# The attention's input norm in a four-stage kernel: statistics, root and shift made in the first stage instead of the second

## The chip, the cores and the metric

The kernel runs on one core of a Trainium2 chip. The metric is the time of one execution on the device in microseconds (us), from the first to the last instruction and what lies around them; smaller is better.

## What is computed

The input is 16 sequences of 512 rows with 128 numbers each. Four residual layers follow one another, and each one normalises its input first (mean and variance over the 128 numbers of a row):

```
x = x + mixer(norm(x))        # projections, softplus, a sum over a state of 16, per row
x = x + ffn(norm(x))          # 128 -> 512 -> 128, binarised weights, gelu
x = x + attention(norm(x))    # linear attention: q, k, v, running sum over rows of k*v, times q
x = x + experts(norm(x))      # 8 experts 128 -> 512 -> 512 -> 128, the best 2 of each row, gelu
norm(x) = (x - mean(x)) / sqrt(var(x) + 1e-5)
```

The change concerns the third of the four norms, the attention's.

## The kernel before

All 8192 rows stay in one tile, `xres`. The work is tiled by sequence: B = 16 items, each of T = 4 blocks of 128 rows. There is no scheduler: every engine has its own hand-written program, and the order on an engine is the order in which its calls are written. Engines meet through counting semaphores (`wait_ge`). `pipeline(engine, lead, tail, body, early)` writes `body(i, u)` out for the first `lead` steps, as a loop of two steps at a time for the middle, and written out again up to step B + `tail` - 1. `live(i)` is true where item i exists.

**First stage**, `mixer_ffn(i, u)` on each engine, one step for each i. A step works on several items at once: the mixer's norm of item i, the mixer of items i-1 and i-2, the FFN's norm of item i-2, the FFN of items i-3 and i-4. On VectorE (DVE) the order of a step is: `mixer_y` of item i-2 (L1424 once, which waits for the logarithm that ScalarE makes at L850; then L1427 four times), the normalising of item i into `xn` (L442, four), the statistics of items i+1 and i-2 (L400, eight), `mixer_z` (L1408, two), a dozen small instructions, the FFN's residual sum of item i-4 (L1460, which counts the semaphore `f_x`), the normalising of item i-2 (L442, four), and `ln_variance` (L426). GpSimd (POOL) adds the mixer's result to x (L684) and makes the roots of both norms by a power (`ln_power`, L435). ScalarE (ACT) copies the transposed rows out of PSUM (L823), makes the mixer's exp and log (L846 to L850, with a table load ahead of them, L843) and the gelu (L837). TensorE (PE) transposes (L1022) and multiplies (L1060, L1069, L1080). In step 16 (B) the attention's norm of item 0 is made in the same way.

**Second stage**, `attend_route(n, v)`: step n runs the attention of item i = n-1 beside the routing of the two items before it (r = i-2 and q = r-1; "routing" picks the experts of a row and scatters the rows to them in DRAM). Two norms are made here by one common chain of instructions, for stream 0 (the attention's input, item i+1) and stream 1 (the experts' input, item r): statistics (`ln_statistics`, L400; those of stream 0 are made a step ahead, L1655), `aggregate` on DVE (L1555, four a stream), `seeds` on ACT (log, exp, half and square, L883 to L890), `polish_start`, `polish` and `shifts` on DVE (a Newton step, L1566 to L1580, one instruction for both streams), then `normalise` on ACT (L896, four a stream), the transposes on PE (L1022) and the products q, k and v (L1114). The rest of the step on DVE is `query` (L1489, eight) and `query_sum` (L1498, four), the third outer product (L523), `mask_states` (L1481), the attention's residual sum (L1503) and the routing's small instructions. POOL makes the other three outer products (L523) and scatters rows (L711). PE makes the running sums (`running_sums`, L1161), `transpose_y` (L1129, L1130), `project` (L1138), `ranks` (L1176), `scores` (L1168) and `states` (L1149).

**Between the stages and after them.** ACT, DVE and PE wait for `f_x` of the last item ahead of the second stage. Then the experts run tile by tile to the end, bound by their own matmuls (L1249 to L1251). The last two items' routing norms are made during the first expert tiles by `tail_norm` and `tail_shift`: statistics (L400), aggregate (L1555), variance + eps (L1747) on DVE, a power on POOL (L731).

Of the kernel before, what the change touches and what calls it, by code (L numbers as in the profile page):

```python
# [38 lines left out]
def build(nc, x_in, W1, b1, W2, b2, W3, b3, fw1, fb1, fw2, fb2, Wq, Wk, Wv, Wc, Ltri,  # L39
# [26 lines left out]
    with ExitStack() as ctx:  # L66
# [50 lines left out]
        shift = sb("shift", [P, 2, T])  # L117
        aggr = sb("aggr", [P, 2, T, 2])
        logv = sb("logv", [P, 2, T])
        seed = sb("seed", [P, 2, T])  # L120
        nhalf = sb("nhalf", [P, 2, T])
# [128 lines left out]
        seedsq = spare[:, 448:456].rearrange("p (v t) -> p v t", t=T)  # L250
        resid = spare[:, 456:464].rearrange("p (v t) -> p v t", t=T)
        rstd_ps = spare[:, 464:472].rearrange("p (v t) -> p v t", t=T)
# [48 lines left out]
        ln_done = sem2("ln_done")  # L301
        ln_aggr = sem("ln_aggr")
# [334 lines left out]
        def _(pool):  # L637
# [53 lines left out]
            ln_power(pool, 0, 0)  # L691
            pipeline(pool, 4, 2, mixer_ffn, early=2)
# [36 lines left out]
            def tail_power(n):  # L729
                wait_apart(pool, consts, (t_veps, n + 1))  # L730
                pool.tensor_tensor(rstd[:, 1, :], veps[:, 1, :], neghalf[:, 1, :], ALU.pow).then_inc(t_rstd, 1)  # L731
# [88 lines left out]
        def _(act):  # L820
# [56 lines left out]
            def seeds(n, i, r):  # L877


                streams = [v for v, k in ((0, i), (1, r)) if live(k)]  # L880
                s = slice(streams[0], streams[-1] + 1)
                act.wait_ge(ln_aggr, n)
                act.activation(logv[:, s, :], aggr[:, s, :, 1], ACT.Ln, bias=eps[:, 0:1]).then_inc(ln_log, 1)  # L883
                act.wait_ge(ln_log, n)
                act.activation(seed[:, s, :], logv[:, s, :], ACT.Exp, scale=-0.5).then_inc(ln_seed, 1)
                act.wait_ge(ln_seed, n)
                act.activation(nhalf[:, s, :], seed[:, s, :], ACT.Copy, scale=-0.5)
                if live(n - 1):
                    act.wait_ge(k_state_masked, n)
                act.activation(seedsq[:, s, :], seed[:, s, :], ACT.Square).then_inc(ln_seeded, 1)  # L890
# [9 lines left out]
            def normalise_rows(step, r, u):  # L900
# [3 lines left out]
                normalise(step, 1, B + r, x_of(r), xrow[u])  # L904

            def attend_route(n, v):
                i, u = n - 1, 1 - v
                r = i - 2
                if (live(i + 1) or live(r)) and not opens(n):
                    seeds(n, i + 1, r)  # L910
                if live(r) and not live(i):
                    normalise_rows(n, r, u)
                if live(i - 1):
                    copy_yT(i - 1)
                if live(i + 1) and not opens(n):
                    normalise(n, 0, B + i + 1, x_of(i + 1), xn[1 - u])
                if live(r) and live(i):
                    normalise_rows(n, r, u)
# [77 lines left out]
            normalise_rows(B + 1, B - 2, 0)  # L996
# [3 lines left out]
            normalise_rows(B + 2, B - 1, 2)  # L1000
# [16 lines left out]
        def _(pe):  # L1017
# [124 lines left out]
            def states(i, u):  # L1142
# [3 lines left out]
                after(pe, ln_shift, i)  # L1146
# [198 lines left out]
        def _(dve):  # L1345
# [84 lines left out]

            def mixer_ffn(i, u):
# [42 lines left out]
            pipeline(dve, 4, 4, mixer_ffn, early=2)  # L1474
# [75 lines left out]
            def aggregate(*norms):  # L1550

                for v, n in norms:
                    wait_apart(dve, consts, (ln_stats[v], n + 1))
                    for t in range(T):
                        last = dve.bn_aggr(aggr[:, v, t, :], stats[v][:, t, :])  # L1555
                last.then_inc(ln_aggr, 1)

            def live_streams(i, r):
                streams = [v for v, k in ((0, i), (1, r)) if live(k)]
                return slice(streams[0], streams[-1] + 1)  # L1560

            def polish_start(n, i, r):

                s = live_streams(i, r)
                dve.wait_ge(ln_seeded, n)
                dve.scalar_tensor_tensor(resid[:, s, :], aggr[:, s, :, 1], EPS, seedsq[:, s, :], ALU.add, ALU.mult)\  # L1566
                    .then_inc(ln_resid, 1)

            def polish(n, i, r):

                s = live_streams(i, r)
                dve.wait_ge(ln_resid, n)
                dve.scalar_tensor_tensor(rstd_ps[:, s, :], resid[:, s, :], -3.0, nhalf[:, s, :], ALU.add, ALU.mult)
                dve.scalar_tensor_tensor(rstd[:, s, :], resid[:, s, :], -3.0, nhalf[:, s, :], ALU.add, ALU.mult)\
                    .then_inc(ln_polished, 1)

            def shifts(n, i, r):
                s = live_streams(i, r)
                dve.wait_ge(ln_polished, n)
                dve.scalar_tensor_tensor(shift[:, s, :], rstd_ps[:, s, :], -1.0, aggr[:, s, :, 0], ALU.mult, ALU.mult)\  # L1580
# [24 lines left out]
            def attend_route(n, v):  # L1605
# [4 lines left out]
                norms = (live(i + 1) or live(r)) and not opens(n)  # L1610
# [12 lines left out]
                if norms:  # L1623
                    polish_start(n, i + 1, r)
                if live(q):
                    places(q)
                if norms:
                    polish(n, i + 1, r)
                if live(i):
                    query(i, u, 0, 1)  # L1630
                if norms:
                    shifts(n, i + 1, r)
# [21 lines left out]
                if live(i + 2):  # L1654
                    ln_statistics(dve, 0, B + i + 2, x_of(i + 2), (f_x, B))  # L1655
# [86 lines left out]
            def tail_norm(n):  # L1742

                ln_statistics(dve, 1, 2 * B - 2 + n, x_of(B - 2 + n), (k_x, B - 1 + n))
                aggregate((1, 2 * B - 2 + n))
                dve.wait_ge(ln_aggr, B + 1 + n)
                dve.tensor_scalar(veps[:, 1, :], aggr[:, 1, :, 1], EPS, None, ALU.add).then_inc(t_veps, 1)  # L1747

            def tail_shift(n):
                dve.wait_ge(t_rstd, n + 1)  # L1750
                dve.scalar_tensor_tensor(shift[:, 1, :], rstd[:, 1, :], -1.0, aggr[:, 1, :, 0], ALU.mult, ALU.mult)\
# [82 lines left out]
```

## Time and profile before

| | |
|---|---|
| time, median of 3 runs | 1106.86 us (1105.52 to 1108.99) |
| the profiled execution: its own time | 1105.3 us |
| its span, first to last instruction | 1103.7 us |
| busy in the span | PE 1042.5, PE weight loads 903.5, DVE 856.2, ACT 557.1, POOL 564.4 us |
| mean granted TensorE clock | 0.978 of full speed |
| the chain that ended last, by engine | PE 79%, DVE 8%, ACT 4%, issue 3%, POOL 3%, DMA 2% |

The profile comes from one execution. An engine's busy time is the time in which it had an instruction in work; instructions overlap, so a busy time is no proof of a full engine. The chain that ended last is followed back from the last instruction, at each step to whatever released it. The first stage ends with the last L1460 at 199 us, the second runs to about 458 us, the experts fill the rest.

### The profile page before, as it was taken

To read this page: it belongs to the slowest core of one execution; us is meant where nothing else is said; L and a number is where in the kernel's file an instruction comes from. 1 tells how busy PE (TensorE), PEld (TensorE's weight loads), DVE (VectorE), ACT (ScalarE), POOL (GpSimd) and SP (SyncE) were. 2 spreads that over 40 slices of the span, in tenths; PEclk is the share of its full clock that TensorE was granted. 3 is DMA by queue.
4 is the path that set the end of the run, shared out by engine and by line. 5 is a ranking of instruction groups with operands and counts; after the bars stand their busy time and mean duration, and the time that the engine had idled before them with its cause. 6 is when DMAs were issued, how large, how long until landed. Compare 5 with 4: busy or idle time off the path is not lost.

```text
span 1103.7 us, 25600 instructions
## 1 busy us (share of the span) xinstructions
PE 1042.5 (94%) x7495; PEld 903.5 (82%) x7495; DVE 856.2 (78%) x2777; ACT 557.1 (50%) x1263; POOL 564.4 (51%) x623
## 2 busy tenths in 40 slices
PE   2699999999999999889899999999999999999994
PEld 1477776666666666689899999999999999999994
DVE  5799996699999999967567686776776776776663
ACT  2488887445545545444344454454544444544442
POOL 3233332447888887756544545445445444444343
PEclk8699999999999999899999999999999999999998
DMA  5100000001111111434332433324233323322221
GB/s 154 42 1 0 0 1 0 1 20 49 42 56 53 39 53 51 122 75 94 89 47 40 93 54 48 84 41 91 48 51 74 49 50 73 52 30 30 30 29 15
DMA packets 76434, 54.43 MB, mean 49 GB/s; under 512 B 7925, under 2 KB 70601, under 8 KB 76361
## 3 DMA queue, kind: packets, MB, share of 16 engines
q0 software_dynamic: 26176, 26.89, 14.3%
q1 hardware_dynamic: 50184, 26.66, 8.9%
q8 instruction: 34, 0.56, 0.2%
q14 instruction: 40, 0.32, 0.1%
HBM read 26.90 MB, written 26.62 MB: 48 GB/s over the span
## 4 chain that ended last, share of the span: by engine, by line
PE 79%; DVE 8%; ACT 4%; issue 3%; POOL 3%; DMA 2%; DVEq 0%; POOLq 0%; ACTq 0%; SPq 0%
PE ps L1249 11%; PE ps L1251 11%; PE ps L1250 11%; PE ps L1161 9%; PE ps L1114 4%; PE ps L1069 3%; PE ps L1241 3%; PE ps L1274 3%; PE ps L1243 3%; PE ps L1242 3%; PE ps L1276 3%; PE ps L1275 3%; PE ps L1149 2%; PE ps L1022 2%; PE ps L1230 1%
## 5 line engine op out<-in xcount | busy, mean ns | idle before, releaser
L1249 PE MATMUL ps<-g1h,wh 128*128 128x256 f32 x1072 | 314.4, 293 | 3.0 <-ACT region L963 2.2
L1251 PE MATMUL ps<-g1h,wl 128*128 128x256 f32 x1072 | 302.5, 282 | 0.0
L1250 PE MATMUL ps<-g1l,wh 128*128 128x256 f32 x1072 | 302.1, 282 | 0.0
L758 POOL DMA_INDIRECT out_dram<-region,ids_cur x134 | 212.7, 1588 | 150.2 <-DVE region L1694 111.8
L1249 PEld LDWEIGHTS ps<-g1h,wh 128*128 128x128 f32 x1072 | 202.4, 189 | 4.5 <-issue 2.4
L1250 PEld LDWEIGHTS ps<-g1l,wh 128*128 128x128 f32 x1072 | 202.9, 189 | 0.0
L1251 PEld LDWEIGHTS ps<-g1h,wl 128*128 128x128 f32 x1072 | 202.3, 189 | 0.0
L711 POOL DMA_INDIRECT dispatched<-xrow,idx x128 | 131.4, 1026 | 50.5 <-issue 31.8
L968 ACT ACTIVATE region<-ps,ebias 128x256 f32<-128x256 f32 x67 | 31.9, 476 | 240.9 <-PE ps L1276 240.9
L957 ACT ACTIVATE region<-ps,ebias 128x256 f32<-128x256 f32 x268 | 113.0, 475 | 70.1 <-PE ps L1243 69.6
L1161 PE MATMUL ps<-region,tri 128*128 128x512 f32 x256 | 122.0, 599 | 2.0 <-DVE region L1489 1.5
L1681 DVE TENSOR_TENSOR g2l<-region,g2h 128x256 fp32r<-128x256 f32 x268 | 115.2, 430 | 9.2
L1681 DVE TENSOR_TENSOR g1l<-region,g1h 128x256 fp32r<-128x256 f32 x268 | 114.0, 426 | 9.3
L963 ACT ACTIVATE region<-ps,ebias 128x256 f32<-128x256 f32 x268 | 105.2, 474 | 15.7 <-PE ps L1251 15.0
L523 POOL TENSOR_TENSOR region<-region 128x1024 f32<-128x1024 f32 x48 | 93.1, 1957 | 36.8 <-ACT region L867 36.1
L1679 DVE CAST g2h<-region 128x256 fp32r<-128x256 f32 x268 | 83.0, 310 | 17.0 <-ACT region L963 15.7
L1489 DVE TENSOR_TENSOR region<-ps,region 128x512 f32<-128x512 f32 x128 | 85.7, 682 | 6.9 <-PE ps L1161 6.8
L1674 DVE TENSOR_TENSOR xl<-ps,xh 128x256 fp32r<-128x256 f32 x67 | 28.5, 425 | 70.7 <-ACT xh L950 70.7
L1679 DVE CAST g1h<-region 128x256 fp32r<-128x256 f32 x268 | 77.5, 289 | 5.4 <-PE ps L1251 3.7
L1694 DVE COPY region<-ps 128x256 f32<-128x256 f32 x67 | 28.4, 424 | 68.1 <-PE ps L1282 63.4
L749 POOL COPY ids_cur<-ids_mid 128x2 int32<-128x2 int32 x67 | 13.7, 204 | 129.8 <-DMA out_dram<-region,ids_cur 129.7
L435 POOL TENSOR_TENSOR rstd<-veps,neghalf 128x4 f32<-128x4 f32 x33 | 36.1, 1095 | 85.5 <-DVE veps L426 85.5
(213 smaller groups left out, 2382.1 us busy)
## 6 DMA issues: line engine op xcount, KB each, us to landing
region<-dispatched SPq DMA_DIRECT2D x67, 132.0 KB
wraw<-in_L_ffn_W_dram POOLq DMA_DIRECT2D x24, 256.0 KB, 4.0
dispatched<-padrow SPq DMA_DIRECT2D x36, 132.0 KB
xres<-in_L_attn_x_dram SPq DMA_DIRECT2D x16, 256.0 KB, 2.9
out_dram<-xres SPq DMA_DIRECT2D x16, 256.0 KB, 2.4
wraw<-in_L_ffn_W_dram POOLq DMA_DIRECT2D x6, 512.0 KB, 4.2
out_dram<-region,ids_cur POOLq DMA_INDIRECT x134, 3.4
dispatched<-xrow,idx POOLq DMA_INDIRECT x128, 2.4
```

The costliest lines, as they stand in the source:

```text
L523: return engine.tensor_tensor(kv[KV_OF[t]].rearrange("p (h e d) -> p h e d", e=HD, d=HD), k4.to_broadcast([P, NH, HD, HD]), v4.to_broadcas ...
L711: pool.indirect_dma_start(out=xdisp, out_offset=bass.IndirectOffsetOnAxis(ap=idx[u][:, k, t:t + 1], axis=0), in_=xrow[u][:, t, :], in_offs ...
L758: pool.indirect_dma_start(out=out, out_offset=bass.IndirectOffsetOnAxis(ap=ids_cur[:, s:s + 1], axis=0), in_=yout[:, s, :], in_offset=None ...
L957: act.activation(g1f[:, c, :], l1_ps[c % 2][:, :], ACT.Gelu, bias=ebias[p][:, c:c + 1])\
L963: act.activation(g2f[:, c, :], l2_of(g, c), ACT.Gelu, bias=ebias[p][:, EC + c:EC + c + 1])\
L1161: pe.matmul(cum_ps[half][:, :], tri[:, :], kv[KV_OF[t]][:, half * HALF:half * HALF + HALF], start=True, stop=True).then_inc(k_cum, 1)
L1249: pe.matmul(bank, wh[p][:, at2:at2 + P], g1h[:, k, :], start=(k == 0), stop=False)
L1250: pe.matmul(bank, wh[p][:, at2:at2 + P], g1l[:, k, :], start=False, stop=False)
L1251: last = pe.matmul(bank, wl[p][:, at2:at2 + P], g1h[:, k, :], start=False, stop=(k == EC - 1))
L1489: dve.tensor_tensor(prod[t % 2][:, half * HALF:half * HALF + HALF].rearrange("p (h e d) -> p h e d", e=HD, d=HD), cum_ps[half][:, :].rearr ...
L1679: dve.tensor_copy(gh[:, c, :], gf[:, c, :]).then_inc(hi, 1)
L1681: dve.tensor_tensor(gl[:, c, :], gf[:, c, :], gh[:, c, :].bitcast(F32), ALU.subtract).then_inc(lo, 1)
```

## The change

DVE makes the attention's statistics in the first stage, right at the end of the step in which the item's residual sum was made: `attention_statistics(i - 4)`. POOL makes the root in the next step (`attention_power`, a power of minus one half), and DVE the shift at the end of that step (`attention_shift(i - 5)`). Root and shift of all 64 blocks are kept in two small tiles, `rstdk` and `shiftk`. In the second stage the common chain has only stream 1 left, its tiles lose the stream's dimension, and `normalise` on ACT reads the kept numbers; it waits for the shift of the last item. The stage-1 loops of DVE and POOL now write out six steps ahead of the loop and five behind the last item.

```diff
+        statsk = sb("statsk", [P, T, 6])
+        aggrk = [sb(f"aggrk{u}", [P, T, 2]) for u in range(2)]
+        vepsk = [sb(f"vepsk{u}", [P, T]) for u in range(2)]
+        rstdk = sb("rstdk", [P, B * T])
+        shiftk = sb("shiftk", [P, B * T])
...
         def _(pool):
...
+            def attention_power(m, u):
+                pool.wait_ge(k_veps, m + 1)
+                pool.tensor_tensor(rstdk[:, rows(m * T, T)], vepsk[u][:, :], neghalf[:, 0, :], ALU.pow)\
+                    .then_inc(k_rstd, 1)
+
             def mixer_ffn(i, u):
                 j = i - 2
+                if live(i - 5):
+                    attention_power(i - 5, 1 - u)
                 if live(j):
                     wait_apart(pool, consts, (a_y, j + 1))
...
-            pipeline(pool, 4, 2, mixer_ffn, early=2)
+            pipeline(pool, 6, 5, mixer_ffn, early=2)
...
         def _(act):
...
-            def normalise(step, v, n, x, dst, *free):
+            def normalise(i, dst):
 
-                wait_apart(act, consts, (ln_shift, step), (xT_done[v], n - 1), *free)
+                wait_apart(act, consts, (k_shift, B), (xT_done[0], B + i - 1))
                 for t in range(T):
-                    last = act.activation(dst[:, t, 0:D], x[:, t, :], ACT.Identity, bias=shift[:, v, t:t + 1],
-                                          scale=rstd[:, v, t:t + 1])
-                last.then_inc(ln_done[v], 1)
+                    last = act.activation(dst[:, t, 0:D], x_of(i)[:, t, :], ACT.Identity,
+                                          bias=shiftk[:, rows(i * T + t, 1)], scale=rstdk[:, rows(i * T + t, 1)])
+                last.then_inc(ln_done[0], 1)
...
             def attend_route(n, v):
...
-                if (live(i + 1) or live(r)) and not opens(n):
-                    seeds(n, i + 1, r)
+                if live(r):
+                    seeds(n, r)
...
         def _(pe):
...
             def states(i, u):
 
                 pe.wait_ge(k_qkv_copied, 5 * i + T - 1)
                 after(pe, k_state_masked, i)
-                after(pe, ln_shift, i)
+                after(pe, ln_shift, i - 2)
...
         def _(dve):
...
+            def attention_statistics(m, u):
+                wait_apart(dve, consts, (f_x, m + 1))
+                for t in range(T):
+                    last = dve.bn_stats(statsk[:, t, :], x_of(m)[:, t, :])
+                last.then_inc(k_stats, 1)
+                wait_apart(dve, consts, (k_stats, m + 1))
+                for t in range(T):
+                    last = dve.bn_aggr(aggrk[u][:, t, :], statsk[:, t, :])
+                last.then_inc(k_aggr, 1)
+                dve.wait_ge(k_aggr, m + 1)
+                dve.tensor_scalar(vepsk[u][:, :], aggrk[u][:, :, 1], EPS, None, ALU.add)\
+                    .then_inc(k_veps, 1)
+
+            def attention_shift(m, u):
+                dve.wait_ge(k_rstd, m + 1)
+                dve.scalar_tensor_tensor(shiftk[:, rows(m * T, T)], rstdk[:, rows(m * T, T)], -1.0,
+                                         aggrk[u][:, :, 0], ALU.mult, ALU.mult).then_inc(k_shift, 1)
...
                 if normed(i + 1):
                     ln_variance(dve, (0, i + 1))
+                if live(i - 4):
+                    attention_statistics(i - 4, u)
+                if live(i - 5):
+                    attention_shift(i - 5, 1 - u)
...
-            pipeline(dve, 4, 4, mixer_ffn, early=2)
+            pipeline(dve, 6, 5, mixer_ffn, early=2)
...
-                if norms:
-                    aggregate(*[(v, B + k) for v, k in ((0, i + 1), (1, r)) if live(k)])
+                    aggregate(r)
...
-                if live(i + 2):
-                    ln_statistics(dve, 0, B + i + 2, x_of(i + 2), (f_x, B))
```

Left out are the same edit in `seeds`, `polish_start`, `polish`, `shifts` and the two tail functions, which lose the stream's index and keep their instructions, half as wide.

On DVE, the end of a step in the first stage's loop and the beginning of the next one, before (names are output<-inputs; `region` holds the mixer's tiles):

```order
L1460 TENSOR_TENSOR xres<-xres,ps 128x512
L442 TENSOR_SCALAR region<-xres,nmean,rstd 128x128 [waits ln_rstd1,xT_done1]
L442 TENSOR_SCALAR region<-xres,nmean,rstd 128x128 x3
L426 TENSOR_TENSOR veps<-var,diffsq 128x4 [waits ln_moments0]
L1424 SCALAR_TENSOR_TENSOR region<-region 128x512 [waits a_s,a_ln]
```

and the same place now:

```order
L1499 TENSOR_TENSOR xres<-xres,ps 128x512
L454 TENSOR_SCALAR region<-xres,nmean,rstd 128x128 [waits ln_rstd1,xT_done1]
L454 TENSOR_SCALAR region<-xres,nmean,rstd 128x128 x3
L438 TENSOR_TENSOR veps<-var,diffsq 128x4 [waits ln_moments0]
L1455 BN_STATS statsk<-xres 128x6 [waits f_x,consts]
...
L1459 BN_AGGR aggrk<-statsk 128x2 [waits k_stats,consts]
L1459 BN_AGGR aggrk<-statsk 128x2 x3
L1462 TENSOR_SCALAR vepsk<-aggrk 128x4 [waits k_aggr]
...
L1467 SCALAR_TENSOR_TENSOR shiftk<-rstdk,aggrk 128x4
L1445 SCALAR_TENSOR_TENSOR region<-region 128x512 [waits a_s,a_ln]
```

Ten instructions now stand between the step's last instruction and the next step's first one (the lines in between that are left out are three more BN_STATS and register instructions).

On POOL, the end of the first stage and the first outer products of the second, before:

```order
L684 TENSOR_TENSOR xres<-xres,region 128x512 [waits a_y,consts]
L435 TENSOR_TENSOR rstd<-veps,neghalf 128x4 [waits ln_veps1]
L523 TENSOR_TENSOR region<-region 128x1024 [waits k_qkv_copied] x3
```

and now:

```order
L703 TENSOR_TENSOR xres<-xres,region 128x512 [waits a_y,consts]
L447 TENSOR_TENSOR rstd<-veps,neghalf 128x4 [waits ln_veps1]
L694 TENSOR_TENSOR rstdk<-vepsk,neghalf 128x4 [waits k_veps] x3
L535 TENSOR_TENSOR region<-region 128x1024 [waits k_qkv_copied] x3
```

The first outer products now stand behind the powers of the last three items.

## Rows read from the trace of the kernel before

**Rows 1.** Stretches: length; busy PE, PEld, DVE, ACT, POOL; granted clock; DMA.

```profile
64.50:171.90 107.40, 106.00 (x630) 78.91 (x631) 101.42 (x420) 91.21 (x121) 39.08 (x34) 1.00 0.00 0
240.00:420.00 180.00, 180.00 (x1017) 119.95 (x1016) 174.88 (x586) 90.48 (x234) 150.16 (x117) 1.00 0.15 48
```

**Rows 2.** Chain of waits, second stage: start us, us, what.

```profile
by line: PE ps L1161 41.5%; PE ps L1114 18.3%; PE ps L1149 12.5%; PE ps L1130 5.4%; PE ps L1168 4.9%; PE ps L1138 4.8%; PE ps L1022 4.7%; PE ps L1129 3.6%; PE ps L1119 3.5%; PE ps L1176 1.8%
...
279.51 1.72 PE ps L1161 x4
...
295.76 1.72 PE ps L1161 x4
```

**Rows 3.** Chain of waits, first stage.

```profile
98.21 1.55 DVE stats L400 x8
...
112.80 0.64 ACT region L850
```

**Rows 4.** DVE in order of time: start, us; in brackets idle before, released by.

```profile
54.90 0.69 DVE L1424 SCALAR_TENSOR_TENSOR region<-region 128x512 f32<-128x512 f32 x1 [3.14 <-ACT region L850]
...
103.56 0.69 DVE L1424 SCALAR_TENSOR_TENSOR region<-region 128x512 f32<-128x512 f32 x1
...
113.47 0.69 DVE L1424 SCALAR_TENSOR_TENSOR region<-region 128x512 f32<-128x512 f32 x1 [0.49 <-ACT region L850]
...
123.07 0.68 DVE L1424 SCALAR_TENSOR_TENSOR region<-region 128x512 f32<-128x512 f32 x1
...
181.44 0.69 DVE L1424 SCALAR_TENSOR_TENSOR region<-region 128x512 f32<-128x512 f32 x1 [0.97 <-ACT region L850]
```

**Rows 5.** L1424 in the whole span: count, first and last; idle before.

```profile
L1424 DVE SCALAR_TENSOR_TENSOR region<-region x16: 681/691/693, 33.1 to 181.4; 128x512 f32<-128x512 f32 x16
...
  ACT region L850: 7.1, 8
```

**Rows 6.** DVE and POOL, tail of the second stage, in order of time.

```profile
459.96 0.87 DVE L400 BATCH_NORM_STATS2 stats<-xres 128x6 f32<-128x128 f32 x4
...
460.93 0.38 DVE L1555 BATCH_NORM_AGGREGATE aggr<-stats 128x2 f32<-128x6 f32 x4
461.35 0.17 DVE L1747 TENSOR_SCALAR veps<-aggr 128x4 f32<-128x4 f32 x1
461.43 0.19 DVE L1534 TENSOR_TENSOR ps<-ps,carry 128x32 f32<-128x32 f32 x1
...
461.67 1.05 POOL L731 TENSOR_TENSOR rstd<-veps,neghalf 128x4 f32<-128x4 f32 x1 [0.95 <-DVE veps L1747]
```

**Rows 7.** DVE in one step of the second stage, in order of time.

```profile
291.52 0.86 DVE L400 BATCH_NORM_STATS2 stats<-xres 128x6 f32 x4
...
295.65 0.62 DVE L1555 BATCH_NORM_AGGREGATE aggr<-stats 128x2 f32<-128x6 f32 x8
```

**Rows 8.** First stage, powers on POOL and DVE beside them, in order of time.

```profile
103.72 1.39 POOL L435 TENSOR_TENSOR rstd<-veps,neghalf 128x4 f32<-128x4 f32 x1 [1.38 <-DVE veps L426]
...
104.28 1.14 DVE L1427 SCALAR_TENSOR_TENSOR region<-xn,region 128x128 f32<-128x128 f32 x4
...
113.05 1.01 POOL L435 TENSOR_TENSOR rstd<-veps,neghalf 128x4 f32<-128x4 f32 x1 [1.38 <-DVE veps L426]
```

**Rows 9.** Change of stage, all engines, in order of time.

```profile
195.14 0.69 DVE L1460 TENSOR_TENSOR xres<-xres,ps 128x512 f32<-128x512 f32 x1 [6.31 <-PE ps L1080]
...
198.93 0.69 DVE L1460 TENSOR_TENSOR xres<-xres,ps 128x512 f32<-128x512 f32 x1 [3.10 <-PE ps L1080]
...
200.22 5.77 POOL L523 TENSOR_TENSOR region<-region 128x1024 f32<-128x1024 f32 x3 [12.61 <-ACT region L867]
...
203.69 3.87 PE L1161 MATMUL ps<-region,tri 128*128 128x512 f32 x8
...
208.23 0.66 PE L1022 MATMUL ps<-ident,xn 128*128 128x128 f32 x4 [0.67 <-ACT xn L896]
```

**Rows 10.** Chain of waits, end of the second stage.

```profile
427.84 0.20 DVE ps L1534
```

More of the change, by code:

```diff
@@ L116, in build @@
         rstd = sb("rstd", [P, 2, T])
[L117 to L121, printed above, removed]
+        rstdr = sb("rstdr", [P, T])
+        shift = sb("shift", [P, T])
+        raggr = sb("raggr", [P, T, 2])
+        logv = sb("logv", [P, T])
+        seed = sb("seed", [P, T])
+        nhalf = sb("nhalf", [P, T])
+        statsk = sb("statsk", [P, T, 6])
[3 more added lines that the diff above has]
+        shiftk = sb("shiftk", [P, B * T])
         xres = sb("xres", [P, B * T, D])
@@ L301, in build @@
         ln_done = sem2("ln_done")
+        k_stats = sem("k_stats")
+        k_aggr = sem("k_aggr")
+        k_veps = sem("k_veps")
+        k_rstd = sem("k_rstd")
+        k_shift = sem("k_shift")
         ln_aggr = sem("ln_aggr")
@@ L875, in copy_yT, with seeds, normalise_rows @@
                 act.activation(yT, yT_ps[:, :], ACT.Copy).then_inc(k_yT_copied, 1)
[L877 to L887, printed above, removed]
+            def seeds(n, r):
+                act.wait_ge(ln_aggr, r + 1)
+                act.activation(logv[:, :], raggr[:, :, 1], ACT.Ln, bias=eps[:, 0:1]).then_inc(ln_log, 1)
+                act.wait_ge(ln_log, r + 1)
+                act.activation(seed[:, :], logv[:, :], ACT.Exp, scale=-0.5).then_inc(ln_seed, 1)
+                act.wait_ge(ln_seed, r + 1)
+                act.activation(nhalf[:, :], seed[:, :], ACT.Copy, scale=-0.5)
                 if live(n - 1):
                     act.wait_ge(k_state_masked, n)
[L890 to L894 removed]
+                act.activation(seedsq, seed[:, :], ACT.Square).then_inc(ln_seeded, 1)
+            def normalise(i, dst):
+                wait_apart(act, consts, (k_shift, B), (xT_done[0], B + i - 1))
                 for t in range(T):
[L896 to L900 removed]
+                    last = act.activation(dst[:, t, 0:D], x_of(i)[:, t, :], ACT.Identity,
+                                          bias=shiftk[:, rows(i * T + t, 1)], scale=rstdk[:, rows(i * T + t, 1)])
+                last.then_inc(ln_done[0], 1)
+            def normalise_rows(r, u):
                 if u < 2:
@@ L903, in normalise_rows @@
                 act.activation(xrow[u][:, :, D].bitcast(I32), ids[:, rows(r * T, T)], ACT.Copy)
-                normalise(step, 1, B + r, x_of(r), xrow[u])
+                wait_apart(act, consts, (ln_shift, r + 1), (xT_done[1], B + r - 1))
+                for t in range(T):
+                    last = act.activation(xrow[u][:, t, 0:D], x_of(r)[:, t, :], ACT.Identity, bias=shift[:, t:t + 1],
+                                          scale=rstdr[:, t:t + 1])
+                last.then_inc(ln_done[1], 1)
             def attend_route(n, v):
@@ L999, in _ @@
             gelu1(1, 0, (0, 1))
-            normalise_rows(B + 2, B - 1, 2)
+            normalise_rows(B - 1, 2)
             gelu2(0, 0)
@@ L1548, in row_numbers, with aggregate, polish_start, polish @@
                         .then_inc(r_idx, 1)
[L1550 to L1555, printed above, removed]
-                last.then_inc(ln_aggr, 1)
[L1558 to L1574, printed above, removed]
+            def aggregate(r):
+                wait_apart(dve, consts, (ln_stats[1], B + r + 1))
+                for t in range(T):
+                    last = dve.bn_aggr(raggr[:, t, :], stats[1][:, t, :])
+                last.then_inc(ln_aggr, 1)
+            def polish_start(r):
+                dve.wait_ge(ln_seeded, r + 1)
+                dve.scalar_tensor_tensor(resid, raggr[:, :, 1], EPS, seedsq, ALU.add, ALU.mult).then_inc(ln_resid, 1)
+            def polish(r):
+                dve.wait_ge(ln_resid, r + 1)
+                dve.scalar_tensor_tensor(rstd_ps, resid, -3.0, nhalf[:, :], ALU.add, ALU.mult)
+                dve.scalar_tensor_tensor(rstdr[:, :], resid, -3.0, nhalf[:, :], ALU.add, ALU.mult)\
                     .then_inc(ln_polished, 1)
[L1577 to L1580, printed above, removed]
+            def shifts(r):
+                dve.wait_ge(ln_polished, r + 1)
+                dve.scalar_tensor_tensor(shift[:, :], rstd_ps, -1.0, raggr[:, :, 0], ALU.mult, ALU.mult)\
                     .then_inc(ln_shift, 1)
```

38 lines of the change are left out of this document (19 added, 19 removed).

## The prediction

> **What bounds the kernel now.** I looked first at the stretches. In the second stage PE is busy in all of 180 us and DVE in 174.88 of them; in the first stage's steady part PE is busy in 106.00 of 107.40 us and DVE in 101.42, at the full granted clock in both [rows 1]. Busy times can't say which of two nearly full engines sets the pace, so the chain of waits decides. In the second stage it lies on PE alone, instruction behind instruction: the shares by line hold no other engine and no "issue", and one step is 295.76 - 279.51 = 16.25 us of PE work [rows 2]. Nothing that another engine does sooner shortens such a step.
>
> The first stage looks different: the chain crosses from DVE's statistics over PE to ACT's logarithm and back to DVE [rows 3]. DVE in order of time shows how close these are. L1424, the first instruction of a step, starts at 103.56, 113.47 and 123.07 us. Two steps are 19.51 us, and in one of the two DVE waited 0.49 us for ACT's logarithm; in the other it waited for nothing [rows 4]. DVE's own work is thus (19.51 - 0.49) / 2 = 9.51 us a step, and ACT is later than that by 0.49 us in every second step. In the first stage DVE sets the pace, with next to no slack; the reader is to see that the waits are much smaller than what the change puts there.
>
> **The cost of the inserted work.** The change puts ten DVE instructions between a step's last instruction and the next step's L1424. The kernel has this sequence once already, at the tail of the second stage: four statistics from 459.96, four aggregates from 460.93, variance + eps at 461.35, the next instruction at 461.43 [rows 6]. So the statistics, two waits for DVE's own results and the sum take 461.43 - 459.96 = 1.47 us. The shift is one more small instruction, 461.43 - 461.35 = 0.08 us, and its wait is for a root made a step earlier. Together **1.55 us a step**. Without any wait for own results it would be 4 x 1.55 / 8 = 0.78 us for the statistics [rows 3], 4 x 0.62 / 8 = 0.31 us for the aggregates [rows 7] and 2 x 0.08 us: 1.25 us, the lower bound. The wait behind the statistics costs (460.93 - 459.96) - 0.78 = 0.19 us. Three more like it, for the register work of the loop, would make 1.55 + 0.57 = 2.12 us, the upper bound. I take 1.55, as it is the same sequence on the same tiles' shapes.
>
> How often it is paid: L1424 runs 16 times, in steps 2 to 17 [rows 5]. Steps 4 to 16 insert ahead of the L1424 of steps 5 to 17, so 13 times. What DVE waited there is absorbed first. L1424 waited 8 times for ACT, 7.1 us in all [rows 5]: 3.14 us in step 4, ahead of anything inserted, 0.97 us in step 17, and six times 0.49 us [rows 4]. ACT's logarithm does not move with the insertion, since it hangs on `mixer_z` of the step before it. Twelve insertions cost 12 x 1.55 - 6 x 0.49 = 15.7 us, and the one ahead of step 17 costs 1.55 - 0.97 = 0.6 us. Together **+16.2 us**.
>
> The statistics of the last three items cost nothing on DVE: DVE idled 6.31 and 3.10 us ahead of the last two L1460 [rows 9], and each insertion is 1.55 us. Those of the last item take the place of the statistics and aggregates of stream 0 that DVE made at that moment before. Without that cover they would cost 1.55 us each.
>
> **POOL's new power.** It costs about 1.05 us [rows 6] once a step. POOL idles 1.38 us ahead of one power alone [rows 8], and the new one starts 0.32 us after its input (461.67 - 461.35, rows 6). That is about when L1424 starts, so it ends some 1.3 us into the 0.69 us of L1424 and 1.14 us of L1427 [rows 4, 8], before POOL's next work, the mixer's sum, is due. So nothing on POOL is late. If it were, the FFN's statistics would be late next.
>
> **The change of stage.** Two things move. ACT's normalising of item 1 no longer waits for the Newton chain; before, the transposes behind it started on PE at 208.23 us, 0.67 us late [rows 9]. Against that, POOL's first outer product stands behind the power of the last item, and ACT, PE and DVE all wait for outer products in the end. The last residual sum ends at 198.93 + 0.69 = 199.62 us [rows 9]; 1.39 us to the start of variance + eps, 0.32 us to the power and 1.05 us for it [rows 6], with 0.1 us of start-up, give 202.5 us instead of 200.22. Three products take 5.77 us [rows 9], so the first ends at 204.4 and the second at 206.35 us. PE's first running sums start at 204.4 instead of 203.69; its second ones wait for the second product, take 1.72 us as four instructions do [rows 2], and the transposes begin at about 208.1 instead of 208.23 us. The two cancel: **0**, with -1.0 us if POOL's delay is not felt and +2.3 us if it is felt in full.
>
> **What leaves the second stage.** Four statistics and four aggregates on DVE in each of 15 items, 0.78 + 0.31 = 1.09 us a step [rows 3, 7], half the width of the small Newton instructions, and a wait ahead of ACT's normalising. As the step is PE's from end to end, all of it goes into idle time: **0**. In the stage's last steps the chain does reach DVE, but it enters behind PE's ranks at L1534 [rows 10], and what follows there is the routing's and the queries' work, which stays. `aggregate`, earlier in that step, lies ahead of PE's work, not behind it: 0.
>
> **Sum.** 16.2 + 0 + 0 = +16.2 us on the profiled execution's 1105.3 us, 1121.5 us. That execution lies 1.6 us under the median of the runs, 1106.86 us, so I expect 1123.1 us from a measurement.
>
> **Rivals.** First, *the second stage is DVE's after all*. For it: DVE is busy in 97% of the stretch [rows 1]. If PE had 1.09 us or more of hidden idle time in each step, the removed work would come back in full: 15 x 1.09 = 16.4 us, and the sum would be 1106.86 + 16.2 - 16.4 = 1106.7 us, no change. Against it: there is no wait on the chain at all [rows 2]. The Trainium skill, "Perfetto Trace Analysis", section "Identifying the Most-Contended Engine", reads busy time for VectorE but not for TensorE, where it takes the weight loads' share instead; those are busy in 119.95 of 180 us here, so by that rule this rival would be the forecast. I hold that the chain is nearer to the question than either share. Chance 0.06.
>
> Second, *POOL's power blocks DVE*. It would run beside L1424 and L1427; if either had to wait for it in full, 13 steps would cost another 1.05 us each, 13.7 us, and the time would be 1136.8 us. Against it: a power that began at 103.72, 0.16 us after L1424 [rows 4, 8], took 1.39 us where one that began at 113.05 took 1.01, and L1427 ran in 1.14 us beside the longer one. POOL was stretched, DVE was not. The Trainium skill, "SBUF — State Buffer", section "Who interferes with whom", says that GpSimd and a VectorE instruction with two inputs in SBUF exclude each other on a shared port, whichever starts first holding it for its whole instruction. The first half of that agrees with the 1.39 us; a DVE instruction held back by a power is not seen here. Chance 0.06.
>
> Third, *a new wait replaces the old one at the change of stage*: POOL's delay of 2.3 us is felt in full, as the running sums feed DVE's queries and those feed the next sums. 1123.1 + 2.3 = 1125.4 us. Against it are the waits of PE in that stretch (0.67 us ahead of the transposes alone, rows 9). Chance 0.12.
>
> **How the numbers follow.** The forecast has 0.76. With 1.25 us a step the first stage costs 12 x 1.25 - 2.94 + 0.28 = 12.3 us, with 2.12 us it costs 25.4 - 2.94 + 1.15 = 23.6 us. With the opening's -1.0 at the low end that is 1118.2 us, and 1130.5 us at the high end. The runs before spread over 3.5 us, so the low end is put at 1116; 1131 holds the opening rival too. Outside stay the other two rivals and a little of the forecast, less than 0.2. Within 0.3% (3.3 us, about what a measurement of this kernel can tell from no change) falls most of the first rival; faster by more would need that rival and a cheaper first stage: 0.03. Same 0.04, slower 0.93.
>
> **What would show it.** Right: the steps of the first stage grow from 9.75 to about 11.1 us, L1445 (the old L1424) no longer waits for ACT, the insertion from its first statistic to the next L1445 takes 1.5 to 1.6 us, the second stage keeps 16.25 us a step with DVE's busy time down by about 1 us in each, and the transposes that open it stand 8 to 9 us behind the last residual sum as before. Wrong: waits for POOL or ACT in the first stage, a step of the second stage under 16 us, L1445 or L1448 longer than 0.69 and 1.14 us, or a granted clock under 1.00 in the first stage, where PE would now idle more.

## The result, and the profile after

The changed kernel takes 1123.64 us (median of 4 runs, 1121.57 to 1125.00) against 1106.19 us for the kernel before beside it: a ratio of 1.0162, 95% interval 1.0142 to 1.0182, so 17.45 us slower. The forecast was 1123.1 us. The profiled execution took 1123.53 us with a span of 1121.2 us.

The stretches of the changed kernel, with the columns of [rows 1]:

```profile
64.50:184.00 119.50, 106.88 (x610) 75.29 (x609) 113.60 (x509) 90.28 (x118) 49.77 (x43) 1.00 0.00 0
250.00:430.00 180.00, 180.00 (x1022) 120.26 (x1021) 167.16 (x497) 89.09 (x234) 143.70 (x112) 1.00 0.14 46
```

In the first stage PE fell from nearly always busy [rows 1] to 106.88 of 119.50 us: it now waits for DVE (12.8 us ahead of its transposes for DVE's normalising, where 1.9 us stood before). In the second stage DVE lost 7.7 us of work in 180 us (174.88 to 167.16), and PE is as full as it was. The chain of waits of one step there:

```profile
by line: PE ps L1182 45.9%; PE ps L1135 16.5%; PE ps L1170 9.5%; PE ps L1151 6.1%; PE ps L1159 5.5%; PE ps L1043 5.4%; PE ps L1189 4.9%; PE ps L1150 4.1%; PE ps L1140 2.7%; PE ps L1197 2.0%
...
280.80 1.72 PE ps L1182 x4
...
297.06 0.43 PE ps L1182
```

A step is 297.06 - 280.80 = 16.26 us, against 16.25 [rows 2], and again no engine but PE is on it. What left DVE there went into idle time.

DVE in order of time, from one insertion to the next:

```profile
54.85 0.69 DVE L1445 SCALAR_TENSOR_TENSOR region<-region 128x512 f32<-128x512 f32 x1 [3.09 <-ACT region L869]
...
108.80 0.87 DVE L1455 BATCH_NORM_STATS2 statsk<-xres 128x6 f32 x4
109.77 0.38 DVE L1459 BATCH_NORM_AGGREGATE aggrk<-statsk 128x2 f32<-128x6 f32 x4
110.18 0.17 DVE L1462 TENSOR_SCALAR vepsk<-aggrk 128x4 f32<-128x4 f32 x1
110.33 0.16 DVE L1467 SCALAR_TENSOR_TENSOR shiftk<-rstdk,aggrk 128x4 f32 x1
110.44 0.69 DVE L1445 SCALAR_TENSOR_TENSOR region<-region 128x512 f32<-128x512 f32 x1
...
119.78 0.86 DVE L1455 BATCH_NORM_STATS2 statsk<-xres 128x6 f32 x4
...
121.89 0.69 DVE L1445 SCALAR_TENSOR_TENSOR region<-region 128x512 f32<-128x512 f32 x1 [0.45 <-issue]
...
133.06 0.69 DVE L1445 SCALAR_TENSOR_TENSOR region<-region 128x512 f32<-128x512 f32 x1
...
198.47 0.68 DVE L1445 SCALAR_TENSOR_TENSOR region<-region 128x512 f32<-128x512 f32 x1
```

Two steps are 133.06 - 110.44 = 22.62 us against 19.51 [rows 4]. One insertion takes 110.44 - 108.80 = 1.64 us; the next takes 121.89 - 119.78 = 2.11 us, of which 0.45 us is "issue", idle time without a waiting partner. It is found at the loop's turns alone, three times, and L1445 no longer waits for ACT but in step 4, as its row by line shows beside [rows 5]:

```profile
L1445 DVE SCALAR_TENSOR_TENSOR region<-region x16: 681/692/694, 33.1 to 198.5; 128x512 f32<-128x512 f32 x16
...
  ACT region L869: 3.1, 1
  issue: 1.4, 3
```

The change of stage, DVE, POOL and PE in order of time, beside [rows 9]:

```profile
215.94 0.69 DVE L1499 TENSOR_TENSOR xres<-xres,ps 128x512 f32<-128x512 f32 x1 [1.37 <-PE ps L1101]
...
219.35 5.77 POOL L535 TENSOR_TENSOR region<-region 128x1024 f32<-128x1024 f32 x3
...
219.41 1.90 DVE L1467 SCALAR_TENSOR_TENSOR shiftk<-rstdk,aggrk 128x4 f32<-128x4 f32 x1 [1.06 <-POOL rstdk L694]
...
221.35 3.96 PE L1182 MATMUL ps<-region,tri 128*128 128x512 f32 x8 [0.48 <-POOL region L535]
...
225.14 0.60 PE L1043 MATMUL ps<-ident,xn 128*128 128x128 f32 x4
...
243.84 0.68 DVE L1546 TENSOR_TENSOR xres<-xres,ps 128x512 f32<-128x512 f32 x1
```

The transposes stand 225.14 - 215.94 = 9.20 us behind the start of the last residual sum (9.30 before, rows 9) and 8.51 us behind its end, as forecast. But the first running sums stand 5.41 us behind it (4.76 before), and the last shift (the median of all sixteen is 0.16 us) took 1.90 us beside POOL's outer product.

Two parts of a run move by themselves: between the profiles of all kernels here the start of step 4 lies from 52.59 to 55.32 us, and the time from the last added projection to the span's end from 639.4 to 643.9 us (without the run that changes the routing). So the table measures between these, from the profiles: A, two steps of the loop, from L1445's start in step 10 to that in step 12; B, from its start in step 4 to the last residual sum; C, from there to the first added projection, L1546; D, from step 4 to the last of these. Lines are the changed kernel's; their counterparts stand for them. Each of these comes from one profile, but where the opening of the second stage is the same C agrees within 0.02 us (changed, e4 and e6; e5 and e7; e8 and e9; e11 and e12), so differences of 0.2 us in C can be read.

| kernel | median us | ratio to before (95%) | A | B | C | D |
|---|---|---|---|---|---|---|
| before | 1106.19 | | 19.51 | 144.03 | 27.23 | 408.69 |
| changed | 1123.64 | 1.0162 (1.0142 to 1.0182) | 22.61 | 161.09 | 27.90 | 426.50 |
| e1 without stage-1 work | 1113.74 | 1.0070 (1.0044 to 1.0097) | 19.51 | 143.52 | 27.15 | 407.73 |
| e2 before + stage-1 work | 1125.43 | 1.0175 (1.0144 to 1.0206) | 22.62 | 161.07 | 28.39 | 426.53 |
| e3 power twice | 1124.57 | 1.0168 (1.0138 to 1.0198) | 22.65 | 162.38 | 28.88 | 428.96 |
| e4 spread | 1116.14 | 1.0085 (1.0056 to 1.0113) | 21.35 | 154.04 | 27.90 | 419.23 |
| e5 POOL waits | 1123.93 | 1.0167 (1.0139 to 1.0194) | 22.60 | 161.02 | 28.20 | 426.31 |
| e6 written out | 1121.58 | 1.0142 (1.0112 to 1.0172) | 21.83 | 158.26 | 27.89 | 423.49 |
| e7 = e4 + e5 | 1115.80 | 1.0091 (1.0063 to 1.0119) | 21.34 | 154.05 | 28.19 | 419.69 |
| e8 outer product first | 1121.79 | 1.0141 (1.0111 to 1.0170) | 22.61 | 161.07 | 27.72 | 426.29 |
| e9 = e4 + e6 + e8 | 1116.33 | 1.0096 (1.0066 to 1.0127) | 20.92 | 152.44 | 27.74 | 417.57 |
| e10 before, written out | 1104.50 | 0.9997 (0.9983 to 1.0011) | 19.26 | 142.72 | 27.23 | 407.00 |
| e11 = e8 + second product waits | 1122.71 | 1.0154 (1.0135 to 1.0174) | 22.60 | 161.07 | 27.15 | 425.42 |
| e12 = e9 + second product waits | 1113.74 | 1.0072 (1.0051 to 1.0094) | 20.90 | 152.40 | 27.15 | 416.92 |

Of the change's 17.81 us in D, 17.06 lie in B, 0.67 in C, and 0.08 in all the rest of the second stage.

### The profile page after: what moved, and what is told of

Read it like the earlier page. It is cut to its first block, busy times and chain, and to the rows that moved or that the text cites. A ratio compares the mean times of both kernels' runs of the same rounds, so it can differ in the third digit from the quotient of the medians.

```text
span 1121.2 us, 25656 instructions
## 1 busy us (share of the span) xinstructions
PE 1045.3 (93%) x7495; PEld 901.8 (80%) x7495; DVE 867.5 (77%) x2809; ACT 556.9 (50%) x1255; POOL 582.4 (52%) x639
## 4 chain that ended last, share of the span: by engine, by line
PE 73%; DVE 15%; issue 4%; POOL 4%; DMA 2%; ACT 1%; DVEq 1%; POOLq 0%; ACTq 0%; SPq 0%
PE ps L1270 11%; PE ps L1272 11%; PE ps L1271 11%; PE ps L1182 9%; PE ps L1135 3%; PE ps L1295 3%; PE ps L1262 3%; PE ps L1297 3%; PE ps L1296 3%; PE ps L1264 3%; PE ps L1263 3%; DVE stats L412 2%; PE ps L1170 2%; PE ps L1043 1%; PE ps L1151 1%
## 5 line engine op out<-in xcount | busy, mean ns | idle before, releaser
L842 ACT ACTIVATE xnT<-ps 128x512 f32<-128x512 f32 x64 | 38.0, 593 | 82.5 <-PE ps L1043 82.1
```

## Experiments

**Take the stage-1 work out of the changed kernel (e1).**

```diff
-                if live(i - 4):
-                    attention_statistics(i - 4, u)
-                if live(i - 5):
-                    attention_shift(i - 5, 1 - u)
...
-                if live(i - 5):
-                    attention_power(i - 5, 1 - u)
...
+            pool.memset(rstdk[:, :], 1.0)
+            pool.memset(shiftk[:, :], 0.0)
...
-                wait_apart(act, consts, (k_shift, B), (xT_done[0], B + i - 1))
+                wait_apart(act, consts, (f_x, B), (xT_done[0], B + i - 1))
```

> The changed kernel without the stage-1 work: attention's statistics, aggregates, power and shift are left out (13 insertions in the saturated steps and the last three items'); the reciprocal root is a constant 1 and the shift a constant 0, so attention's input is not normalised, the routing falls out otherwise, and the experts may take another time. Stage 2 is as in the changed kernel, without attention's part of the norm chain. My theory (stage 2 is bound by TensorE, the whole loss is stage 1's DVE): the last residual sum back at 199 us, the change of stage as before (transposes at 208.1 to 208.3), 16.25 us a step in stage 2, ranks of the last items at 427.5, in all 1104 to 1108 us, that is the kernel before, no faster. Rival 1 (stage 2 is bound by DVE, the change pays 16 x 1.09 us there): 1087 to 1091 us. A third reading (the loss comes from something else of the change, as the longer written-out parts of DVE and POOL): stays above 1112.

The stages came as my theory has them: A is 19.51 us again, and D 407.73, 0.96 us under the kernel before. DVE is rid of all of this norm in both stages, and the second gives nothing for it. The total, 1113.74, missed the expected range and is one that the third reading allows. D speaks against that reading, and the row of busy times says where the rest lies: PE issued 7571 matmuls, 76 more than the changed kernel, as the other routing gives the experts more to do, and from the last projection to the end it took 1114.8 - 463.05 = 651.8 us instead of the 640.1 of before.

```profile
PE 1052.9 (94%) x7571; PEld 914.3 (82%) x7571; DVE 849.7 (76%) x2667; ACT 559.2 (50%) x1265; POOL 568.2 (51%) x630
```

**Add it to the kernel before (e2).** The functions of the diff ahead of the prediction, into tiles that nobody reads:

```diff
+                if live(i - 4):
+                    attention_statistics(i - 4, u)
+                if live(i - 5):
+                    attention_shift(i - 5, 1 - u)
```

> The kernel before with the stage-1 work added and its result not used: statistics, aggregates, power and shift of attention's norm are made in stage 1 as in the changed kernel, and stage 2 still makes its own. My theory: the same stage 1 as the changed kernel (two steps in 22.6 us, last residual sum at 216), stage 2 unchanged at 16.25 a step, so 1106.2 + 17 = 1123 (1121.5 to 1125). Rival 1 (stage 2 bound by DVE, so the changed kernel owes 17 us to its stage 2): 1138 to 1142 us. If a part of the loss sits in the change of stage (the shared stretch of POOL and DVE), 0.7 us less than the changed kernel, as here no shift follows the last statistics into the first outer product's reach in any other way than there.

D is 426.53 us, the changed kernel's within 0.03, although its second stage still makes its own statistics. So that work is free where it was, and the first rival (about 1140 us) falls, although the median, 1125.43 us, lies 0.4 us over the expected range. C did not come shorter, as the last sentence has it, but 0.49 us longer, for a cause that was not traced.

**POOL's power twice (e3).**

```diff
                 pool.wait_ge(k_veps, m + 1)
+                pool.tensor_tensor(rstdk2[:, rows(m * T, T)], vepsk[u][:, :], neghalf[:, 0, :], ALU.pow)
```

> The changed kernel with POOL's attention power made twice (the first into a tile of its own). My theory: POOL has idle time ahead of each x-sum and DVE's next reader of it is 1.3 us away, so 0 to +1 us (1123.6 to 1124.6); L1445 after it keeps 0.69 us. Rival 2 (a power on POOL holds DVE back, 1.05 us each): +12 to +14, 1136 to 1138 us.

Two steps are 22.65 instead of 22.61 us, and L1445's counterpart keeps 0.69 us: in the loop a power does not hold DVE back. The "issue" ahead of L1445's counterpart is 1.4 us in three times, as with one power, so POOL does not make it. The median rose by 0.93 us, inside the expected 0 to 1, but D by 2.46: B grew by 1.29 us, 0.69 of them behind the L1445 of step 17, where DVE waits 2.21 us instead of 1.51 for POOL's mixer sum, and C by 0.98 us, about one power. In that step and in the opening POOL's power lies on the path.

**The same instructions, spread over the step (e4).** The aggregates go behind `mixer_sum`, the sum with epsilon behind `ln_halves`, the shift ahead of the statistics, and POOL's power behind the mixer norm's.

```diff
+                if live(i - 5):
+                    attention_aggregate(i - 5, 1 - u)
...
+                if live(i - 5):
+                    attention_veps(i - 5, 1 - u)
...
-                if live(i - 4):
-                    attention_statistics(i - 4, u)
                 if live(i - 5):
                     attention_shift(i - 5, 1 - u)
+                if live(i - 4):
+                    attention_statistics(i - 4, u)
...
```

> The changed kernel with the same instructions in other places: the statistics last in the step; the aggregates, the sum with epsilon and POOL's power in the next step, each behind other instructions, the shift ahead of the next statistics; so no instruction waits for its own engine's result just before, and the loop's branch has 0.87 us of work over it. My theory (0.36 us of the 1.6 us insertion is waiting for own results, 0.45 us a loop turn is the exposed branch): 12 x 0.36 + 3 x 0.45 = 5.7 us less, 1118 (1116 to 1120); two steps in 21.4 to 21.6 us instead of 22.62. If the price is the instructions' time itself, no change: 1123 to 1124. If an early insertion delays what PE waits for (xn of the next transposes), slower: over 1125.

B fell by 7.05 us, more than the 5.7 of the theory; two steps take 21.35 us, just under the 21.4 to 21.6 expected, and the median, 1116.14 us, is at the low end of its range. DVE in order of time:

```profile
112.31 0.21 DVE L1440 TENSOR_REDUCE region<-region 128x4 f32<-128x64 f32 x1
112.44 0.36 DVE L1461 BATCH_NORM_AGGREGATE aggrk<-statsk 128x2 f32<-128x6 f32 x4
112.73 0.12 DVE L438 TENSOR_TENSOR veps<-var,diffsq 128x4 f32<-128x4 f32 x1
...
115.25 0.86 DVE L1455 BATCH_NORM_STATS2 statsk<-xres 128x6 f32 x4
116.18 0.69 DVE L1445 SCALAR_TENSOR_TENSOR region<-region 128x512 f32<-128x512 f32 x1
```

Four aggregates now move the next instruction by 112.73 - 112.44 = 0.29 us instead of 0.41 (109.77 to 110.18), and at the loop's turn L1445 follows the statistics without the 0.45 us, though the loop is still there.

**No loop (e6).**

```diff
-            pipeline(dve, 6, 5, mixer_ffn, early=2)
+            for i in range(B + 5):
+                mixer_ffn(i, i % 2)
```

> The changed kernel with DVE's stage-1 steps all written out, no loop; the same instructions in the same order. My theory (0.45 us of idle at each of three turns of the loop is the branch, which no longer lies beside queued work): no idle ahead of L1445's line at steps 10, 12, 14, two steps in 22.2 us instead of 22.62, and 3 x 0.45 = 1.35 us less in all, 1122.3 (1121 to 1124). Rival (the idle is an own-result wait of DVE, or code that is fetched): the idle stays, or grows, with 1123.6 or more.

The "issue" entry is gone from L1445's line:

```profile
L1445 DVE SCALAR_TENSOR_TENSOR region<-region x16: 681/684/693, 33.0 to 195.1; 128x512 f32<-128x512 f32 x16
...
  ACT region L869: 2.7, 1
```

B fell by 2.83 us, twice the expected 1.35, and two steps take 21.83 us where 22.2 were expected. So the loop costs more than the 0.45 us of idle time. Its control:

**The kernel before without its loop (e10).** The same edit there.

> The kernel before with DVE's stage-1 steps written out, nothing else. Theory: there the loop's turn lies beside queued work and beside waits for ACT (two steps 19.51 in the loop, 19.42 in the steps already written out), so 0 to 0.5 us less, 1105 (1102.5 to 1107). Rival (the loop costs the kernel before as much as the changed one, so the runs of the changed kernel gain nothing that the kernel before could not have too): 2 to 3 us less, 1102.

B fell by 1.31 us, between the two expectations, and the time by nothing that can be told (0.9997). So about 1.5 us of the changed kernel's loss are its own exposure at the loop's turns. e6 lost the 0.45 us with the waits kept, e4 with the loop kept: it takes the loop's turn together with what stood right ahead of it, short instructions that wait for DVE's own results. Whether e4 owes it to the waits that are gone or to the 0.87 us of statistics that are now last in the step was not separated.

**The opening of the second stage (e5, e8, e11).** In e5 POOL's first outer product waits for the last shift; in e8 it goes ahead of the last power; e11 has e8's order and its second product waits.

```diff
# e5 (e11 with t == 1)
+                if t == 0 and isinstance(i, int) and i == 0:
+                    pool.wait_ge(k_shift, B)
# e8
-            pipeline(pool, 6, 5, mixer_ffn, early=2)
+            pipeline(pool, 6, 4, mixer_ffn, early=2)
...
+            outer(0, 0, 0)
+            mixer_ffn(B + 4, 0)
...
-                if live(i + 1):
+                if live(i + 1) and not (isinstance(n, int) and n == 0):
```

> The changed kernel, with POOL's first outer product of stage 2 waiting for the last item's shift. My theory (the last shift, 1.90 us instead of 0.16, is held by POOL's outer product, which started 0.06 us before it, and mask_states behind it comes 0.78 us late): the shift takes 0.16 us, mask_states starts 4.5 us after the last residual sum (5.30 in the changed kernel, 4.52 in the kernel before), the rest of stage 2 comes 0 to 0.8 us earlier; total 1123.0 (1121.5 to 1124.5), which the times can hardly tell, the profile can. Rival (the shift's length has another cause, as a write of both roots' tile or a record's error): the shift stays at about 1.9 us wherever it starts.

> The changed kernel, with POOL's first outer product ahead of the last item's power. After the run with the waiting POOL, theory: what the opening of stage 2 lost (first added projection 27.90 us after the last residual sum, 27.23 in the kernel before) is POOL's power of the last item, for which the outer products start 3.4 us after that sum instead of 1.3, and PE's L1182 waits for them; not the last shift behind POOL's port. Expected: the first outer product 1.2 to 1.4 us after the last sum, the first added projection 27.2 to 27.6 after it, in spite of a last shift that stays long and ends later; total 0.3 to 0.7 less, 1123.2 (1121.5 to 1124.5). Rival (DVE's late shift and mask_states bind the opening): 27.9 or more, as they come later here.

> The changed kernel with both hindrances of the opening taken away at once: POOL's first outer product ahead of the last item's power, and its second one waiting for the last shift. Taken away singly, the first added projection came 27.72 us (outer product first) and 28.20 us (POOL waiting) after the last residual sum, 27.90 in the changed kernel and 27.23 in the kernel before. Theory (two hindrances side by side, the late outer product and the shift that the outer product holds; each alone hides the other): the shift takes 0.16 us, no wait of TensorE for DVE's query of about 0.85 us, 27.1 to 27.4 us. Rival (something else of the opening, as the late last item itself): 27.7 or more.

In e5 the shift took its 0.16 us, as expected, but C grew to 28.20 us: PE's running sums now waited 0.79 us for the product.

```profile
218.90 0.16 DVE L1469 SCALAR_TENSOR_TENSOR shiftk<-rstdk,aggrk 128x4 f32<-128x4 f32 x1 [1.06 <-POOL rstdk L694]
...
219.14 5.76 POOL L535 TENSOR_TENSOR region<-region 128x1024 f32<-128x1024 f32 x3 [0.28 <-DVE shiftk L1469]
...
221.14 3.96 PE L1184 MATMUL ps<-region,tri 128*128 128x512 f32 x8 [0.79 <-POOL region L535]
```

So my reading of the changed profile, that the held shift is what the opening lost, was wrong as it stood. In e8 the running sums came back to 4.76 us behind the last residual sum (218.42 - 213.66), but the held shift then made DVE's query late and PE waited 0.85 us for it, so C gained 0.18 of the 0.3 to 0.7 expected. (Its median fell by more, 1.85 us; in its profiled execution step 4 began 2.26 us earlier, one of the two parts that move by themselves.)

```profile
218.04 1.90 DVE L1469 SCALAR_TENSOR_TENSOR shiftk<-rstdk,aggrk 128x4 f32<-128x4 f32 x1 [1.06 <-POOL rstdk L694]
...
218.42 1.88 PE L1184 MATMUL ps<-region,tri 128*128 128x512 f32 x4
221.15 1.96 PE L1184 MATMUL ps<-region,tri 128*128 128x512 f32 x4 [0.85 <-DVE region L1534]
```

With both taken away, e11, C is 27.15 us, the kernel before's 27.23. Two hindrances stood side by side, and each alone hid the other.

**The best of this change (e7, e9, e12).** e7 joins e4 and e5; e9 joins e4, e6 and e8; e12 adds e11's wait to e9.

> The spread placing and the waiting POOL together: the best version of this change that the runs so far point to. Expected: the spread kernel's 1116.1 less 0 to 0.8, 1115.8 (1113.5 to 1117.5), still 0.7 to 1.2% slower than the kernel before, since each insertion keeps 1.16 us of DVE's own time (two steps in 21.35 us against 19.52 before). Rival (the kernel before could be beaten by placing alone): under 1106.

> The spread placing, DVE's stage-1 steps written out, and the first outer product ahead of the last power: all that the runs found of the change's avoidable price. Theory: the loop costs 0.8 us in two steps (0.45 its branch, the rest a wait of L454 behind it), of which the spread placing had already covered the branch, so two steps in 20.9 us instead of its 21.35; less 0.4 in the opening; 1113.5 (1111.5 to 1115). What then is left over the kernel before, 8 to 9 us, is the time of the inserted instructions themselves (0.92 us a step in steps that are written out). Rival (all of the price was placing): under 1106.

> The spread placing, written out, with both hindrances of the opening taken away. From L1445's line of step 4 to the last added projection: 417.57 us in the best kernel so far (426.50 in the changed kernel, 408.69 before); theory 417.0 to 417.3, total 1115.5 (1113 to 1117), 8 to 9 us over the kernel before. Rival (the remaining price is placing too): under 412 between the two, under 1110 in all.

e7 came at 1115.80, where it was expected, but not for the expected reason: D is 0.46 us longer than e4's, and C by 0.29, so POOL's wait gained nothing. e9's steps did (A 20.92), but its total, 1116.33, missed the range; though D fell by 2.1 us against e7: in the profiles the stretch behind the last projection took 1.4 us more (641.1 against 639.7), and its runs spread from 1114.97 to 1117.47. e12, 1113.74 us, is the fastest with the change: A 20.90, D 416.92, just under the 417.0 to 417.3 expected. It is still 0.72% slower than the kernel before, and 9.9 us in D over that kernel without its loop. No placing that was tried brought more back.

## Why the prediction held, and where it missed

- **The second stage is PE's: right.** A step went from 16.25 to 16.26 us, and e1 and e2 show it from both sides. DVE's busy time fell by 7.7 x 16.26 / 180 = 0.70 us a step, less than the 1.09 of the working, which changes nothing here. By the rule of the Trainium skill that the first rival cites ("Perfetto Trace Analysis", section "Identifying the Most-Contended Engine") the weight loads, busy in 120.26 of 180 us, one of the two measures that it names for TensorE, would have left TensorE room; the measurement decides for the chain of waits.
- **DVE sets the first stage's pace and the six waits of 0.49 us absorb their part: right.** The waits are gone from L1445, all but step 4's.
- **1.55 us for an insertion: right for those written out, mis-sized in the loop.** From its first statistic to the next L1445 an insertion takes 1.53 us in written-out steps (1.46 in step 4, which has no shift), 1.63 to 1.66 at the loop's entry and inside it, 2.10 to 2.13 at the three turns and 1.77 at the loop's end. The 0.45 us of "issue" at a turn is the part that the sum had not got: I had read the price from the tail, where no branch follows, and kept the loop's register work for the upper bound alone. It stands at three of the six places whose 0.49 us were absorbed. All thirteen insertions take 22.4 us, 2.2 more than 13 x 1.55. With 3.9 us absorbed, B should have grown by 18.5 us; it grew by 17.06 where the term was 16.2. So the steps around the insertions came 1.4 us shorter, which the sum had at nothing: 0.24 us of it is a wait ahead of L454 that fell from 0.28 to 0.04 us in step 4, which is now written out, and the cause of the rest stays open. That the term missed by 0.86 us and not by 2.2 is luck, two errors of opposite sign.
- **The last three items' statistics in idle time: right.** The idle time ahead of the last residual sum went from 3.10 us [rows 9] to 1.37.
- **POOL's power hidden in the first stage: right for one power in the loop**, by e3's A. The second rival falls with it: L1445 and L1448 keep 0.69 and 1.14 us.
- **The change of stage at 0: missed by 0.67 us**, inside its bounds. The transposes came where they were forecast, but the two effects did not cancel behind them, since the first running sums came 0.65 us later and nothing gave that back. The third rival named one cause, POOL's product behind the power; its price of 2.3 us was too high, and it did not have the other, DVE's shift held by that product.
- **The tail at 0: right**, 0.08 us with the whole rest of the stage.

For the profiled execution the sum gave 1121.5 us and 1123.53 came: 1.5 of the 2.0 us are these two misses, 0.86 (what two errors left) and 0.67. That the median came nearer, 0.5 us over the forecast, is luck and no merit of the working: the forecast stood on 1106.86 us for the kernel before, which had 1106.19 beside the changed one.

## What to carry to other kernels

Work that is free beside a full engine is not free elsewhere: ask first which engine's chain the present place lies on, and move it only off that chain. Where a sequence of small dependent instructions must go into a full engine, spread it between independent ones and end the loop's body with a long instruction; here the two together took 7.05 of the 17.06 us off. When a hindrance that is taken away brings nothing, look for a second one beside it before calling it harmless.

## What was not expected of the hardware

An instruction of DVE can wait inside its own recorded time: L1467, 4 elements a partition with two inputs in SBUF, took 1.90 us instead of 0.16 while POOL's 128x1024 product with two inputs in SBUF, begun 0.06 us earlier, ran; in e5, where the product waited for it, it took 0.16. In e11 the sum with epsilon met the product in the same way, and four aggregates right before it did not:

```profile
217.25 1.95 POOL L535 TENSOR_TENSOR region<-region 128x1024 f32<-128x1024 f32 x1 [1.64 <-ACT region L890]
...
217.73 0.38 DVE L1463 BATCH_NORM_AGGREGATE aggrk<-statsk 128x2 f32<-128x6 f32 x4
218.14 1.08 DVE L1466 TENSOR_SCALAR vepsk<-aggrk 128x4 f32<-128x4 f32 x1
...
220.34 0.16 DVE L1471 SCALAR_TENSOR_TENSOR shiftk<-rstdk,aggrk 128x4 f32<-128x4 f32 x1 [1.06 <-POOL rstdk L694]
```

The Trainium skill, "SBUF — State Buffer", section "Who interferes with whom", says that such a lock goes to whichever issues first, for its whole instruction, and that DVE instructions with two SBUF inputs or in a two-port mode fall under it. The 1.90 us agree; the 1.08 us do if the sum ran in a two-port mode, which the trace does not name. The powers of the changed kernel on POOL agree in one order and not in the other. One that began 0.10 us after L1445 took 1.45 us, and L1445 its 0.69. One that began 0.36 us ahead of L1445 took 1.01, and L1445, with two inputs in SBUF, again took 0.69 us. By the rule that L1445 would have been held until the power ended at 121.53 + 1.01 = 122.54 us and would have taken 1.34 us; here the measurement decides, and e3's second power moved two steps by only 0.04 us.

```profile
110.54 1.45 POOL L694 TENSOR_TENSOR rstdk<-vepsk,neghalf 128x4 f32 x1 [0.57 <-DVE vepsk L1462]
...
121.53 1.01 POOL L694 TENSOR_TENSOR rstdk<-vepsk,neghalf 128x4 f32 x1 [0.58 <-DVE vepsk L1462]
```
